# Expert weights all loaded after mLSTM, and eight buffers for the loads of maxima

## What was changed

The maxima get eight buffers (`ND`) in place of four. The block that was reserved for three early w2 is theirs now. No weight of the experts is loaded in mLSTM; the last block issues all sixteen pieces of w1 and all eight w2. The rows of the maxima in DRAM lie 128 elements further apart. The last batches' normalisation is reordered on ACT and DVE, and the fillers beside the routing grow from 8 and 4 to 11 and 6.

```diff
-        m_dram = nc.dram_tensor("run_max", [R, S], F32).ap()
+        m_dram = nc.dram_tensor("run_max", [R, S + P], F32).ap()[:, 0:S]
...
-        NEARLY = 3
-        co = Carve(G[:, NEARLY * I // P * D:NBUF * D], (NBUF - NEARLY * I // P) * D)
-        ND = 4
+        co = Carve(G, NBUF * D)
+        ND = 8
...
                     run_max(u)
                     if u % 2 == 0 and u // 2 + 1 < B:
                         context(u // 2 + 1)
-                    if u >= 4:
-                        e = u // 2 - 2
-                        sp.wait_ge(add_r, 2 * e + 2)
-                        load_w1(sp, e, u % 2)
-                for e in range(NEARLY):
-                    load_w2(sp, e)
-                for e in range(NUNIT // 2 - 2, E):
-                    sp.wait_ge(add_r, 2 * e + 2)
-                    for k in range(KC):
-                        load_w1(sp, e, k)
...
+                for b in range(3):
+                    row_inv_std(b)
                 evict(B - 1)
-                row_inv_std(0)
-                row_inv_std(1)
                 inv_std(B - 1)
-                row_inv_std(2)
...
                 mean_var(1)
+                moments(3)
+                mean_var(2)
+                hidden_rows(0)
+                hidden_rows(1)
                 spread(B - 1)
-                hidden_rows(0)
-                mean_var(2)
+                moments(4)
                 scale(B - 1)
                 for b in range(3, B + 4):
-                    if b < B:
+                    if 5 <= b < B:
                         moments(b)
...
-                    if 1 <= b - 2 < B:
-                        hidden_rows(b - 2)
                     if b < B:
                         mean_var(b)
+                    if 2 <= b - 1 < B:
+                        hidden_rows(b - 1)
...
-                for e in range(NEARLY, E):
+                for e in range(E):
+                    for k in range(KC):
+                        load_w1(sp, e, k)
                     load_w2(sp, e)
...
-                keep_going(8)
+                keep_going(11)
...
-                keep_going(4)
+                keep_going(6)
```

## What the kernel has to compute

```python
# mLSTM, 8 heads of 32, for every batch
log_D = csum_f[:, :, 1:, None] - csum_f[:, :, None, 1:] + ig[:, :, None, :]   # -inf above the diagonal
m = max(log_D, axis=-1)
C = (q @ (k / sqrt(32)).T + einsum(q, rpe[hops])) * exp(log_D - m)
h = C / (maximum(abs(sum(C)), exp(-m)) + 1e-6) @ v
x = x + layernorm_per_head(h) * (1 + ln_w) + ln_b
# experts
logits = layernorm(x) * rn_g + rn_b @ router_w.T + router_b
top_w, top_idx = top_k(logits, 2); top_w = softmax(top_w)
for e in range(8):                       # w1: 256 x 1024, w2: 1024 x 256
    y = gelu(layernorm_e(x) @ w1[e] + b1[e]) @ w2[e] + b2[e]
    out += combine[..., e] * y
```

## The kernel as it stood

| what | value |
|---|---|
| median of 3 runs | 902.26 us |
| profiled execution: its own time / its span | 903.4 / 901.6 us |
| mean granted clock of PE | 0.93 of full speed |
| busy share PE, DVE, ACT, POOL | 84%, 46%, 39%, 49% |
| DMA: HBM read / written | 75.57 / 11.47 MB |
| PE busy, 470 to 490 us (mLSTM) | 14.03 of 20 us |
| DMA share there, and what it moved | 0.93, 191 GB/s |
| PE busy, 610 to 620 us (experts) | 10.00 of 10 us |

### Its profile

How to read it: one execution, slowest core, us unless ns; L and a number is a source line. 1 busy time by engine, 2 the same in 40 slices (tenths; PEclk the granted TensorE clock), 3 DMA queues, 4 the chain that set the end, 5 groups by cost and what they waited for, 6 DMA issues and landing times. The chain is left out here.

```text
span 901.6 us, 17278 instructions
## 1 busy us (share of the span) xinstructions
PE 760.1 (84%) x5908; PEld 689.6 (76%) x5909; DVE 411.2 (46%) x962; ACT 348.3 (39%) x874; POOL 439.4 (49%) x512
## 2 busy tenths in 40 slices
PE   4888888863999999777488777679999999999993
PEld 2677777642999999776377767469999999999992
DVE  2465665543455434221268778823333333333330
ACT  1333333215355444221366653114444444444430
POOL 5555555511777777775145452013444444444441
PEclk9999999985899999889588897989999999999997
DMA  8233333310333633333598875851222222222221
GB/s 275 69 101 94 101 101 93 108 34 18 94 97 100 182 106 101 100 105 88 103 159 200 195 231 176 239 186 30 35 35 36 38 37 35 35 35 37 39 30 18
DMA packets 75286, 87.78 MB, mean 97 GB/s; under 512 B 11936, under 2 KB 65504, under 8 KB 75104
## 3 DMA queue, kind: packets, MB, share of 16 engines
q0 software_dynamic: 19824, 43.93, 20.0%
q1 hardware_dynamic: 54048, 41.82, 17.7%
q10 hardware_dynamic: 1360, 1.31, 0.5%
HBM read 75.57 MB, written 11.47 MB: 97 GB/s over the span
## 5 line engine op out<-in xcount | busy, mean ns | idle before, releaser
L282 POOL DMA_INDIRECT G<-in_rpe,hopi x239 | 234.0, 979 | 130.3 <-issue 49.3
L1678 ACT ACTIVATE G<-ps,U 128x128 f32<-128x128 f32 x312 | 84.9, 383 | 167.1 <-PE ps L1626 167.1
L1626 PEld LDWEIGHTS ps<-G,QT 128*128 128x128 f32 x1248 | 147.4, 194 | 1.9
L1626 PE MATMUL ps<-G,QT 128*128 128x128 f32 x1248 | 147.6, 277 | 0.0
L1635 PE MATMUL ps<-G 128*128 x624 | 142.0, 381 | 1.2 <-DVE G L1811 1.2
L1635 PEld LDWEIGHTS ps<-G 128*128 128x128 f32 x624 | 115.5, 190 | 16.3 <-issue 1.6
L939 PE MATMUL ps<-U,PET 128*128 128x128 f32 (+3 forms) x768 | 103.0, 279 | 1.2 <-DVE U L1016 1.2
L911 PE MATMUL ps<-cst,G 128*128 128x128 f32 x478 | 78.1, 289 | 27.4 <-DMA G<-in_rpe,hopi 17.1
L818 DVE COPY PET<-ps 128x512 f32<-128x512 f32 x64 | 44.1, 691 | 122.0 <-PE ps L911 122.0
L939 PEld LDWEIGHTS ps<-U,PET 128*128 128x128 f32 x768 | 96.7, 198 | 1.5 <-ACT PET L969 1.4
L911 PEld LDWEIGHTS ps<-cst,G 128*128 128x128 f32 x478 | 59.0, 151 | 30.9 <-DMA G<-in_rpe,hopi 19.8
(11 more groups left out here) (232 smaller groups left out, 1195.2 us busy)
## 6 DMA issues: line engine op xcount, KB each, us to landing
G<-run_max SPq DMA_DIRECT2D x16, 512.0 KB, 10.6
U<-in_w SPq DMA_DIRECT2D x16, 512.0 KB, 10.7
G<-in_w SPq DMA_DIRECT2D x8, 1024.0 KB, 11.2
G<-in_rpe,hopi POOLq DMA_INDIRECT x239, 2.8
U<-in_ctx SPq DMA_DIRECT2D x8, 256.0 KB, 3.1
hidden_rows<-QT SPq DMA_DIRECT2D x8, 256.0 KB, 2.1
out<-X SPq DMA_DIRECT2D x1, 2048.0 KB, 14.7
tokens_kept<-X SPq DMA_DIRECT2D x7, 256.0 KB, 2.1
```

What stands on the lines that cost most here:

```text
L282: pool.indirect_dma_start(out=dst, out_offset=None, in_=rpe_d, in_offset=bass.IndirectOffsetOnAxis(ap=hopi[:, n:n + 1], axis=0)) \
L1626: mm = pe.matmul(bank(1 + 2 * u + c // 4, 4, P)[:, c % 4], w1c[u][:, k, c], hT[u][:, k, :], start=(k == 0), stop=(k == KC - 1))
L1678: ins = nc.scalar.activation(gel[u][:, c, :], bank(1 + 2 * u + c // 4, 4, P)[:, c % 4], ACT.Gelu, bias=b1c[u][:, c:c + 1])
```

## Measured

Change in run time: +1.7%.

The changed kernel takes 920.23 us (median of 10 runs, 918.73 to 924.67). The kernel before took 905.89 us in its ten runs of the same comparison. The ratio is 1.0171, with a 95% interval of 1.0140 to 1.0202: slower by 14.3 us by the medians and by 15.5 us by the ratio, with 12.7 to 18.3 us as the interval. It is a small loss, but clear of the noise.

A forecast was written before the change was run, and what follows sets the result against it. Bounds: mLSTM's loop of PE, DVE and ACT, sometimes waiting for maxima; then the routing, beside which the last five w2 arrive. Late weights 43 us minus mLSTM's 14 make 29 us slower: 931 us, range 914 to 945.

The forecast's parts named there:

- The late weights are exposed: Ahead of the experts' first tile: all engines wait for w1 and w2, 65 us of loading, 20 hidden, 43 us late net.
- w1's rate: In the load after mLSTM: w1 flows at about 200 GB/s, so its 8.4 MB take 41 us.
- w2's 24 us: In the load after mLSTM: w2's 8.4 MB at about 350 GB/s take 24 us.
- mLSTM gives time back: In mLSTM: eight maxima buffers and no weights in the queue give 14 us back, reordered tail included.
- What a load of maxima waits for: In mLSTM before the change: POOL's masking waits 31.3 us for maxima behind 512 KB pieces of w1 in the queue.
- Fillers and tail cost nothing: Beside the routing: extra filler matmuls lie in PE's idle time, costing nothing; the reordered tail is within mLSTM's 14 us gain.
- The strongest way to the other side: w1 at 350 GB/s, weights 28 us late, mLSTM giving back 31 us: 899 us; chance of faster 0.05.

## Review

### Why the prediction held in its direction, and where its steps missed

The prediction was 931 us, 29 us slower. The changed kernel takes 920.23 us against 905.89 us, 14 to 16 us slower: the direction is right, and the size is about half. It is slower because all 16.8 MB of the experts' weights are loaded after mLSTM, beside a routing that hides only some 22 us of it. PE's first matmul of the experts came 49.1 us after the start of the routing's last matmuls, in place of 17.8 us. With w1 alone put back into mLSTM the kernel took 892.19 us and that gap was 19.55 us. A second effect in the same change hides about half of the loss: the rows of mLSTM's running maxima lie 384 elements apart in DRAM in place of 256. That one line, alone in the old kernel, gave 887.44 us, where the old kernel beside it took 901.45. Measured from there, the rest of the change costs about 30 us by the ratios to the old kernel (33 us by the bare medians, which come from different sets of runs).

**The late weights are exposed: right, the size too large.** The prediction said that every engine waits for all weights ahead of the first tile, that the old kernel hid 20 us of loading, and that 45 us would come behind the routing, 43 net. The trace shows the mechanism as forecast: PE idle for 30.8 us until the last load of w2. But the time from the routing's last matmuls to the experts' first grew by 31.2 us and not by 43, in three terms. The weights took 57.6 us (from 557.5 to 615.1) and not 65; the loading that the routing hides was 22 us (557.5 to 579.9, the end of DVE's token indices) and not 20; and from the last weight to the first matmul it took 5.8 us, against 9.7 from the token indices on before, so that 4 us were saved there and not 2. The sum is 57.6 - 22.4 - 3.9 = 31.3.

**The failed term is w1's rate.** The prediction took 200 GB/s from SP's timeline, in which four pieces of w1 had taken 10.25 us to issue. With w2 left out, sixteen pieces took 26.73 us to issue and flowed at 290 GB/s: 29 us for w1 in place of 41. With w2's 24 us that makes 53; the 4 to 5 us up to the measured 57.6 are the start of the stream and the landing of its last piece, for which the prediction had no term. The four pieces had stood behind 3 MB of w2. Each of the first three took 2.7 to 2.9 us to issue, close to the 3.0 us that 1 MB of w2 needs at 350 GB/s, and the last 1.6 us. The changed kernel shows the same plainly: the 2 MB copy of the output took 1.72 us to issue, and the 128 KB copy right behind it 4.67 us. So the time of an issue did not follow the size of its own piece. It fits that the issue was held back by what drained ahead of it; that cause was not tested by itself.

**mLSTM gives time back: the size right, the cause wrong.** The prediction gave 14 us for eight buffers and a queue without weights; the stage fell by 15.3 us, from 113.6 to 98.3. But with w1 back in the queue it took 99.6 us, with four buffers (and no weights) 98.0, and with the new pitch as the only edit of the old kernel 99.0. The prediction did not mention the pitch at all, though the diff shows it first. At the old pitch its two causes do count, but for 9.0 us and not 14: there eight buffers gave 5.9 us and the removed weights with the reordered tail 3.1, from one execution of each kernel. At the new pitch all of them together gave 0.7 us (99.0 to 98.3). A likely reading, not tested further, is that they make a slow load easier to bear and have nothing to give once the load is fast. That the forecast gain had the right size was thus luck. Without the pitch line the changed kernel took 927.37 us.

**What a load of maxima waits for.** At the old pitch a load of 512 KB landed in 10.6 us, and in 9.2 us with no weight in the queue. At the new pitch it landed in 6.4 us with the weights and in 5.2 us without. All four had four buffers. So the pitch takes 4 us off a load in either case, and the weights add 1.2 to 1.4 us; the prediction had put the whole wait on the weights. Without weights the DMA engines also spent less time on the same bytes at the new pitch: a busy share of 0.44 over 98.0 us in place of 0.58 over 110.5 us. Every load reads four rows of 1 KB, 128 times over, and the rows of one load lie eight pitches apart: 8 KB before, 12 KB after. The Trainium skill, in DMA: Bandwidth & Descriptors, section "Latency and other measured facts", tells of copies between DRAM tensors that slow down at row pitches of large powers of two, and that recovered when the pitch was padded by 4 KB but not when it was padded by 192 bytes. Its cases start at pitches of 512 KB; the loads here agree in kind, at a distance of 8 KB between the four rows that the padding made 12 KB. Why the rows at that distance are slower to read is not settled by these runs.

**Fillers and tail cost nothing: consistent.** From the tail's start to the routing's last matmuls the kernels before and after take 39.6 and 39.75 us, and the old kernel with the new pitch alone, which has the old tail and the old fillers, 39.9. The reordering and the added fillers were not tried alone, so a small gain and a small loss may cancel there.

**The strongest way to the other side** was w1 at w2's 350 GB/s together with 31 us given back by mLSTM. The first came half of the way (290 GB/s); mLSTM gave 15 us, though by then POOL's wait for the maxima was down from 58.7 to 13.4 us. So a wait of POOL is not worth its full length. At the new pitch PE and DVE are each busy for 76 to 81 of the units' 98 to 99 us; what keeps the units from going below that was not tested.

### What to carry to other kernels

Before a load is moved to where all engines wait for it, set its bytes over the rate of such a piece alone in the queue against the time that is really hidden there: 16.8 MB at some 300 GB/s do not fit behind 22 us. When a change has several parts and one of them is a layout of a few bytes, give it a term of its own; here one line of padding was worth 14 us, as much as was forecast for two structural edits, and it hid that the rest is a loss of some 30 us. Do not read the rate of a piece from the time that its issue took behind other pieces: here that gave 200 GB/s for pieces that flow at 290.

### What the runs showed of the hardware

- Pieces of 512 KB written as rows of 512 bytes (w1) flowed at 290 GB/s alone in the queue, and pieces of 1 MB in rows of 1 KB (w2) at 344 to 359, mostly 348. Alternating, they flowed at 301 to 326 GB/s. With the copy of the output to DRAM right behind, 386 GB/s were moved. The Trainium skill, in DMA: Bandwidth & Descriptors, section "Specifications", names a limit of about 358 GB/s between HBM and one core; w2's 348 lies just under it.
- Reading the same four rows of 1 KB 128 times took 5.2 us per 512 KB, from issue to landing, with the rows 12 KB apart, and 9.2 us with the rows 8 KB apart, with nothing else of size in the queue.
- The time of an issue on SP did not follow the size of its piece: 2 MB took 1.72 us to issue and the 128 KB right behind it 4.67 us.
- PE's granted clock was 0.50 (1.2 GHz) over the first 4 us of the experts both in the kernel before, whose PE had waited 4.7 us just before, and in the changed one, whose PE had waited 30.8 us. The 300 us of the experts differed by 1.0 us.
